# One-core graph-attention block: electing edges by one-hot sums on TensorE, and a reordered first phase

## The chip, the cores and the metric

The program runs on one core of a Trainium2 chip. The metric is its time on the device in microseconds; three runs of the kernel before gave a median of 3215.2 us.

## What is computed

Two GAT layers (4 heads of 256) over 10,000 nodes, then a dense layer, a residual and a gated feed-forward part. The edge list has 10,000 random edges and a self loop for each node.

```python
h = (x @ W).reshape(n, H, C)
al_s = einsum('nhc,hc->nh', h, a_src)   # al_d likewise with a_dst
e = leaky_relu(al_s[src] + al_d[dst], 0.2)
w = exp(e - segment_max(e, dst)[dst])
out = segment_sum(h[src] * (w / segment_sum(w, dst)[dst])[:, :, None], dst)
# x = layernorm(x); twice: relu(gat_conv); then @ Wfc + bfc, + x;
# then layernorm, 8 logits, top 2, gelu(x*p @ W1 + b1) @ W2, + x
```

## The kernel before, in words

Nodes are cut into 79 tiles of 128 rows, two tiles to a pair, 40 pairs (`PAIRS`). There are three phases, each a table of node rows in HBM.

**Phase one** makes `table1`: per tile, normalise (DVE, `a_norm`, a pair at a time), turn with 4 transposes (TensorE, `turn`), split into a high part (ACT, `a_high`) and a low part (DVE, `a_low`), and multiply by W1 in split precision: 3 products x 4 slices of 128 x 3 column thirds = 36 matmuls (`product`). ACT evicts the thirds into `rowa` (`a_evict`), SP stores them. A row has 1024 values and 8 logits; the 8 extra weight columns are made on DVE by `fold`: 8 multiply-and-sum operations for each 128 rows of W1 (`fold1`) and of W2 (`fold2`).

Beside this, phase one **places the edges**. Each edge sits in a [125 x 80] layout. For each target one edge is to be *elected* (it is then handled apart from the rest). DVE and POOL compare each edge with the others in five rounds (`place_repeats(0..4)`, pairs 1 to 5) to set repeats aside, then `place_ballots`; POOL scatters the edge numbers to `elect_dram` by 80 indirect DMAs, and gathers them back by 80 more to see which edge won. `place_counts` (at pair 23, between `a_low(46)` and `a_norm(24)`) waits for those gathers, makes one-hot rows and counts; TensorE sums them over partitions in `totals`, which stands before `turn(48)`. Then come `place_overflow`, `place_lookup`, `place_within`, `place_slots` (to pair 25), 80 indirect scatters of the slots, and a load of `slot_meta`.

**Phase two** (`fast_b`) gathers source rows (`G1`, `HG`), mixes, multiplies by W2 and stores `table2`; **phase three** (`fast_c`) does the same once more with Wfc and the feed-forward part. POOL clears `HG`, `G1` and part of `b2_bc` once `table1` is complete, which gives `cleared`; SP's first loads of phase two wait for it.

Each engine runs its own list in the order in which the code is written, and the lists are tied by semaphores. The order of the DMAs is that of SP's and POOL's lists.

Of the kernel before, what the change touches and what calls it, by code (L numbers as in the profile page):

```python
# [24 lines left out]
COUNT_PAIR = 23  # L25
COUNT_AT = 2 * COUNT_PAIR + 2

# [21 lines left out]
class Space:  # L49

    def __init__(self, nc, start):
        self.nc, self.end = nc, (start + 31) // 32 * 32
# [22 lines left out]
def gnn_ffn_kernel(nc, x, src, dst, w1, as1, ad1, b1, w2, as2, ad2, b2, wfc, bfc, wg, f1, fb1, f2, fb2, out):  # L75
# [20 lines left out]
    FG = FH + EH  # L96
    assert E % EROWS == 0 and EC % BLK == 0 and TILES == 2 * PAIRS - 1 and PAIRS % 2 == 0 and P * 2 == 256
# [8 lines left out]
    with ctx:  # L106
# [46 lines left out]
        AM = agg.take("AM", [P, HEADS, 2 * P])  # L153
        HG = [agg.take(f"HG{b}", [P, 2, 2, ROW]) for b in range(2)]
# [9 lines left out]
        wfc_raw = Space(nc, only_b.end).take("wfc_raw", [P, KH, D])  # L164
        b1_bc = only_b.take("b1_bc", [P, HC])
        b2_bc = only_b.take("b2_bc", [P, ROW])
        rowb = [only_b.take(f"rowb{u}", [P, ROW]) for u in range(2)]
# [11 lines left out]

        phase_a = Space(nc, weights_b.end)  # L180
# [4 lines left out]
        xna = [phase_a.take(f"xna{b}", [P, 2, D]) for b in range(2)]  # L185
        xTa = [phase_a.pair(f"xTa{u}", [P, KD, P]) for u in range(2)]
        rowa = [phase_a.take(f"rowa{u}", [P, ROW]) for u in range(2)]
# [3 lines left out]
        fold_out = phase_a.take("fold_out", [P, C])  # L191
        a_bc = phase_a.take("a_bc", [P, 4, HC])
        dst_i = phase_a.take("dst_i", [P, EC], I32)
        src_i = phase_a.take("src_i", [P, EC], I32)
        edge_id = phase_a.take("edge_id", [P, EC], I32)
        lookup = Space(nc, phase_a.end).take("lookup", [P, BLK, PAIRS])
        others = [phase_a.take(f"others{i}", [P, PROWS, EC], I32) for i in range(2)]
        alike = phase_a.take("alike", [P, PROWS, EC], BF16)
        repeat = phase_a.take("repeat", [P, 2, EC])
        elected = phase_a.take("elected", [P, EC, LANES], I32)  # L200
        ballot = phase_a.take("ballot", [P, EC], I32)
        nobody = phase_a.take("nobody", [P, (ROWS + P) * LANES // P], I32)
        fill = phase_a.take("fill", [P, COLS, 2], I32)
        pairs = phase_a.take("pairs", [P, EC, 2], I32)
# [133 lines left out]
        with nc.Block() as block:  # L338

            @block.sync  # L340
            def _(sp):
# [26 lines left out]
                for j in range(2):  # L368
                    others_load(j)
# [8 lines left out]
                for t in range(TILES):  # L378
                    if t % 2 == 0 and 2 <= t // 2 < EROWS // PROWS:
                        others_load(t // 2)  # L380
# [1521 lines left out]
```

## Time and profile before

| | |
|---|---|
| median of 3 runs (lowest, highest) | 3215.2 us (3211.81, 3219.32) |
| profiled execution, its own time | 3217.63 us |
| its span, first to last instruction | 3215.9 us |
| busy: TensorE, DVE, ACT, POOL | 2860.0, 2194.1, 1340.5, 927.8 us |
| phase one, two, three (about) | 0 to 603, 627 to 1796, 1796 to 3216 us |

The trace is one execution. Times in it are from the start of the span, so a stretch of the program is found by its time and by what runs there.

### The profile page before, as it was taken

Reading aid. Unit: us, or ns where it says so; the run is one execution under the profiler, and the core shown is the slowest. Engines: PE = TensorE matmul, PEld = TensorE weight load, DVE = VectorE, ACT = ScalarE, POOL = GpSimd, SP = SyncE. Lnnn points to the kernel's source line nnn. Section 1 sums busy time; section 2 is a strip of 40 time slices with the busy share of each in tenths; the row PEclk is TensorE's granted clock in tenths of the full one; section 3 lists DMA queues with packets and bytes.
Section 4 is the critical chain, followed back from the end, with each engine's and each line's share of the span. In section 5 each row is a group of like instructions: output and inputs, shape, how many; then the busy total and the mean of one; then the engine's idle time right before and its main releaser. Section 6 shows DMA issues by size and latency. Waiting matters only on the chain. (4 is left out here: it accounts for less than half of the span.)

```text
span 3215.9 us, 49937 instructions
## 1 busy us (share of the span) xinstructions
PE 2860.0 (89%) x17562; PEld 2644.2 (82%) x17563; DVE 2194.1 (68%) x5917; ACT 1340.5 (42%) x2787; POOL 927.8 (29%) x1381
## 2 busy tenths in 40 slices
PE   5899399699999999999999488998998989989987
PEld 5899399599999999999999477777777777777776
DVE  5756275266666666666666377777777877787774
ACT  1222023233333333333333256565565665665653
POOL 1377647210101010101010133433333334333331
PEclk8999799799999999999999699999999999999999
DMA  6444234433333332333231343543544545445431
GB/s 208 136 133 128 60 113 129 158 109 112 106 107 114 112 107 104 116 111 108 103 117 65 124 115 105 140 125 112 139 118 119 146 105 138 126 111 139 120 99 42
DMA packets 153110, 376.25 MB, mean 117 GB/s; under 512 B 37318, under 2 KB 37318, under 8 KB 152847
## 3 DMA queue, kind: packets, MB, share of 16 engines
q1 hardware_dynamic: 87966, 247.71, 22.3%
q0 software_dynamic: 64880, 125.18, 16.3%
q8 instruction: 147, 2.41, 0.3%
q14 instruction: 117, 0.95, 0.1%
HBM read 269.83 MB, written 104.45 MB: 116 GB/s over the span
## 5 line engine op out<-in xcount | busy, mean ns | idle before, releaser
L1719 ACT ACTIVATE hT_hi<-banks 128x512 fp32r<-128x512 f32 x316 | 172.0, 595 | 638.8 <-PE banks L734 638.7
L1389 DVE SCALAR_TENSOR_TENSOR mixed<-banks,small_f,mixed 128x256 f32<-128x256 f32 x632 | 261.6, 476 | 246.5 <-PE banks L725 246.5
L638 PE MATMUL banks<-w_hi,hT_lo 128*128 128x344 f32 x1264 | 328.1, 320 | 0.0
L638 PE MATMUL banks<-w_hi,hT_hi 128*128 128x344 f32 x1264 | 327.0, 320 | 0.0
L638 PE MATMUL banks<-w_lo,hT_hi 128*128 128x344 f32 x1264 | 327.0, 320 | 0.0
L1703 ACT ACTIVATE T<-HG,small_f 128x256 f32<-128x256 f32 x632 | 265.4, 497 | 122.5 <-DVE small_f L1359 119.0
L540 POOL DMA_INDIRECT HG<-table,slot_meta x158 | 158.5, 1003 | 448.5 <-DVE mixed L1381 402.1
L534 POOL DMA_INDIRECT G<-table,slot_meta x80 | 82.7, 1034 | 670.1 <-DVE GS_lo L1343 582.3
L638 PE MATMUL bank<-wfc_hi,hT_hi 128*128 128x512 f32 x632 | 255.8, 405 | 2.7 <-DVE hT_lo L1397 2.0
L1397 DVE SCALAR_TENSOR_TENSOR hT_lo<-banks,hT_hi 128x512 fp32r<-128x512 f32 x316 | 202.1, 681 | 72.0 <-ACT hT_hi L1719 71.9
L638 PE MATMUL bank<-wfc_hi,hT_lo 128*128 128x512 f32 x632 | 248.8, 394 | 0.0
L638 PE MATMUL bank<-wfc_lo,hT_hi 128*128 128x512 f32 x632 | 248.2, 393 | 0.0
L638 PE MATMUL bank<-w_hi,hT_hi 128*128 128x344 f32 x632 | 221.7, 351 | 27.6 <-DVE rowb L1406 26.9
L638 PEld LDWEIGHTS banks<-w_hi,hT_hi 128*128 128x128 f32 x1264 | 224.4, 189 | 3.7
L638 PE MATMUL banks<-f_hi,gT_hi 128*128 128x512 f32 x316 | 133.6, 423 | 103.1 <-DVE gT_lo L1221 53.2
L638 PEld LDWEIGHTS banks<-w_lo,hT_hi 128*128 128x128 f32 x1264 | 223.3, 188 | 0.0
L638 PEld LDWEIGHTS banks<-w_hi,hT_lo 128*128 128x128 f32 x1264 | 222.7, 188 | 0.0
L638 PE MATMUL bank<-w_lo,hT_hi 128*128 128x344 f32 x632 | 202.1, 320 | 0.0
L638 PE MATMUL bank<-w_hi,hT_lo 128*128 128x344 f32 x632 | 201.7, 319 | 0.0
L1646 ACT COPY rowa<-bank 128x344 f32<-128x344 f32 x79 | 35.3, 447 | 372.9 <-PE banks L638 361.1
L563 POOL TENSOR_SCALAR stat_c<-stat_c 128x1 f32<-128x1 f32 x79 | 15.1, 191 | 554.8 <-DVE stat_c L1526 552.1
L638 PEld LDWEIGHTS banks<-f_hi,gT_hi 128*128 128x128 f32 x316 | 60.2, 191 | 139.3 <-DVE ffn_v L1544 66.6
(244 smaller groups left out, 7847.0 us busy)
## 6 DMA issues: line engine op xcount, KB each, us to landing
HG<-table SPq DMA_DIRECT2D x78, 1032.0 KB
table<-rowa SPq DMA_DIRECT2D x79, 516.0 KB, 3.3
table<-rowb SPq DMA_DIRECT2D x79, 516.0 KB, 3.4
x<-bfc_bc POOLq DMA_DIRECT2D x79, 256.0 KB, 3.7
x<-fb_twice POOLq DMA_DIRECT2D x79, 256.0 KB, 6.6
xa<-in_x SPq DMA_DIRECT2D x39, 512.0 KB, 4.9
x<-in_x SPq DMA_DIRECT2D x78, 256.0 KB, 3.3
out<-outb SPq DMA_DIRECT2D x78, 256.0 KB, 2.2
```

The costliest lines, as they stand in the source:

```text
L534: pool.indirect_dma_start(out=G1[s.b][:, :], out_offset=None, in_=table, in_offset=bass.IndirectOffsetOnAxis(ap=index[2], axis=0), bounds_ ...
L540: pool.indirect_dma_start(out=HG[s.b][:, u, 1, :], out_offset=None, in_=table, in_offset=bass.IndirectOffsetOnAxis(ap=index[u], axis=0), b ...
L563: pool.tensor_scalar(a, a, EPS, 0.5, ALU.add, ALU.mult).then_inc(c_root, 1)
L638: ins = pe.matmul(o, l[:, k, :], r[:, k, a:z], start=(k == 0 and i == 0), stop=(k == last and i == 2), skip_group_check=True)
L1389: v.scalar_tensor_tensor(mixed[u][:, cols], bank[banks + h // 2][:, (h % 2) * C:(h % 2 + 1) * C], m.rden[:, u, h:h + 1], mixed[u][:, cols] ...
L1397: v.scalar_tensor_tensor(lo[:, ks, :].rearrange("p k n -> p (k n)"), bank[3 + half], 0.0, hi[:, ks, :].rearrange("p k n -> p (k n)").bitca ...
L1646: act.copy(rowa[u][:, i * W3:(i + 1) * W3], bank[2 + 3 * u + i][:, 0:W3]).then_inc(h1_out, 1)
L1703: act.activation(T0[u][:, cols], HG[s.b][:, u, 1, cols], ACT.Copy, scale=small[s.b].Wn[:, u, 1, h:h + 1]).then_inc(t0_done, 1)
L1719: act.activation(hT[u][0][:, 4 * half:4 * half + 4, :].rearrange("p k n -> p (k n)"), bank[3 + half], ACT.Relu).then_inc(relu_hi, 1)
```

## The change

What it does, part by part:

- **Flags by one-hot sums.** `elect_dram` is loaded whole, by one contiguous DMA, as [128 x 79 x 4]. The winner's edge number now codes row and column (`row * 128 + column`); DVE takes them apart (`place_winners`, pair 17), writes one-hot rows and columns for a quarter of the tiles at a time (`place_hot`, pairs 17 to 20), and TensorE multiplies them, 20 matmuls a quarter (`flags`, pairs 18 to 21); the sum, [125 x 80], is 1 where an edge won (`place_won`).
- **Weights of the logits of layer one** come from TensorE: W1 is turned by 32 transposes, ACT copies them out, and 32 matmuls of two columns take the place of `fold1`. The first product is done third by third, with those 32 before the last third.
- **Repeats**: the five comparisons are merged by an elementwise maximum and reduced once; the counts are halved by additions.
- **Loads in order of use**: the edge list after W1, W2 in eight pieces from pair 4 on, the biases later, and `b1`, `b2` and the first two pairs of `table1` at pair 38. `fold2` does 8 operations a pair (pairs 6 to 13), with the split of W2 right behind.
- **Clearing** goes to DVE, at pairs 31 to 33, and only the halves that need it. For that the buffers of phase one have moved.
- Placing: counts at pair 22, totals 23, lookups 24 and 25, within 26, slots 27.

```diff
@@ SP
-                sp.dma_start(w2_raw[:, :, 0:HC], w2.rearrange("(k p) n -> p k n", p=P)).then_inc(w2_in, 16)
...
+                        if 0 <= q - 4 < KH:
+                            k = q - 4
+                            wait(sp, w2_in[k % 2], 16 * (k // 2))
+                            sp.dma_start(w2_raw[:, k, 0:HC], w2[k * P:(k + 1) * P, :]).then_inc(w2_in[k % 2], 16)
...
+                        if q == PAIRS - 2:
+                            sp.wait_ge(cleared, 1)
+                            sp.dma_start(b1_bc[:, :], b1.partition_broadcast(P)).then_inc(bias_in, 16)
+                            sp.dma_start(b2_bc[:, 0:HC], b2.partition_broadcast(P)).then_inc(bias_in, 16)
...
+                            for early_pair in range(2):
+                                load_h(pair_of(early_pair, 0), table1)
@@ POOL
-                for c in range(EC):
-                    pool.indirect_dma_start(
-                        out=elected[0:EROWS, c, :], out_offset=None, in_=elect_dram.rearrange("(r l) k -> r (l k)", l=LANES),
...
+                pool.dma_start(elected[:, :, :], elect_dram[0:ROWS * LANES, :].rearrange("(p t l) k -> p t (l k)", p=P, l=LANES)
+                               ).then_inc(elected_in, 16)
...
-                for b in range(2):
-                    pool.memset(HG[b][:, :, :, :], 0.0)
-                    pool.memset(G1[b][:, :], 0.0)
-                pool.memset(b2_bc[:, HC:ROW], 0.0).then_inc(cleared, 1)
@@ PE
+                def beside(q):
+                    if 0 <= q - FLAG_PAIR - 1 < FLAG_PARTS or q == TOTAL_PAIR:
+                        pe.wait_ge(xTa_hi, 2 * q + 1)
+                        pe.wait_ge(xTa_lo, 2 * q + 1)
+                    if 0 <= q - FLAG_PAIR - 1 < FLAG_PARTS:
+                        flags(q - FLAG_PAIR - 1)
...
+                def flags(i):
+                    lo, hi = i * FLAG_TILES, min(TILES, (i + 1) * FLAG_TILES)
+                    pe.wait_ge(hot_ready, i + 1)
+                    for t in range(lo, hi):
+                        ins = pe.matmul(flag_ps[0:EROWS, :], row_hot[:, t - lo, :], col_hot[:, t - lo, :], start=(t == lo),
+                                        stop=(t == hi - 1))
+                    ins.then_inc(flagged, 1)
...
+                def weights_of_logits():
+                    pe.wait_ge(w1_copied, 2 * KD)
+                    pe.wait_ge(a_copied, 1)
+                    for k in range(KD):
+                        for c in range(KH):
+                            ins = pe.matmul(logit_ps[:, k, :, c // 2], w1_turned[:, k * KH + c, :], a_col[:, :, c],
+                                            start=(c % 2 == 0), stop=(c % 2 == 1))
...
-                    if t + 1 < TILES:
-                        if t + 1 == COUNT_AT:
-                            totals(t + 1)
+                    if t + 1 < TILES:
+                        if t % 2:
+                            beside_read(t // 2)
                         turn(t + 1)
+                    if t % 2 == 0:
+                        beside(t // 2)
                     product(t)
@@ DVE
                 for q in range(1, PAIRS):
                     a_low(2 * q)
-                    if q == COUNT_PAIR:
-                        place_counts()
+                    if 0 <= q - FLAG_PAIR - 1 < FLAG_PARTS:
+                        place_won(q - FLAG_PAIR - 1)
...
                     if q + 1 < PAIRS:
                         a_norm(q + 1)
...
+                    if q == FLAG_PAIR:
+                        place_winners()
+                    if FLAG_PAIR <= q < FLAG_PAIR + FLAG_PARTS:
+                        place_hot(q - FLAG_PAIR)
```

TensorE, the start of phase one (`w_raw` is W1, `w_turned` its transposes, `xna` the normalised pair). Before, all three thirds of a slice go together:

```order
L650 MATMUL banks<-ident,xna_121 128x128 x8
L638 MATMUL bank<-w_hi,xTa_hi 128x344
L638 MATMUL banks<-w_hi,xTa_hi 128x344 x2
L638 MATMUL bank<-w_lo,xTa_hi 128x344
L638 MATMUL banks<-w_lo,xTa_hi 128x344 x2
```

After:

```order
L736 MATMUL bank<-ident,w_raw 128x128 x4
L736 MATMUL banks<-ident,w_raw 128x128 x4
L765 MATMUL banks<-ident,a_row 128x16
L684 MATMUL banks<-ident,xna_146 128x128 x4
L736 MATMUL banks<-ident,w_raw 128x128 x4
L736 MATMUL bank<-ident,w_raw 128x128 x4
L736 MATMUL banks<-ident,w_raw 128x128 x8
L736 MATMUL bank<-ident,w_raw 128x128 x4
L736 MATMUL banks<-ident,w_raw 128x128 x4
L684 MATMUL banks<-ident,xna_146 128x128 x4
```

The 32 transposes of W1 now stand ahead of the first product; the row `L744 MATMUL banks<-a_col,w_turned 128x2 x32` follows 24 product matmuls later.

DVE where the election is read. Before, at pair 23, in front of the next pair's normalisation:

```order
L1221 TENSOR_TENSOR xTa_lo<-banks,xTa_hi 128x512 x2
L1063 CAST ef<-edge_id 125x80
L1064 TENSOR_REDUCE ef<-elected 125x80
L1066 TENSOR_TENSOR ef<-ef 125x80
L1068 TENSOR_SCALAR ef<-ef 125x80
L1070 TENSOR_TENSOR ef<-ef 125x80
L1072 TENSOR_SCALAR ef<-ef 125x80
L1075 TENSOR_TENSOR onehot_p<-ef,iota_q 125x3200
L1078 TENSOR_REDUCE count_b<-onehot_p 125x200
```

After, at pairs 17 and 18:

```order
L1367 TENSOR_TENSOR xTa_lo<-banks,xTa_hi 128x512
L1162 TENSOR_REDUCE winner<-elected 128x79
L1164 TENSOR_SCALAR winner<-winner 128x79
L1165 TENSOR_SCALAR winner<-winner 128x79
L1167 CAST winner_f<-winner 128x158
L1174 TENSOR_TENSOR row_hot<-winner_f,iota_e 128x2500
L1174 TENSOR_TENSOR col_hot<-winner_f,iota_pair 128x1600
L1367 TENSOR_TENSOR xTa_lo<-banks,xTa_hi 128x512
L1183 COPY ef<-banks 125x80
```

The read of `elected` moved six pairs ahead and behind the normalisation; the read of TensorE's sum (`L1183`) stands in front of one.

POOL from the votes to phase two. Before:

```order
L495 DMA elect<-edge_id,ballot 40960x1 x80
L501 DMA elected<-elect,dst_i 125x4 x80
L509 DMA slots<-pairs,slot_idx 25600x2 x80
L514 DMA slot_meta<-slots 128x400
L521 MEMSET HG_85 128x4128
L522 MEMSET G_0_87 128x1032
L521 MEMSET HG_86 128x4128
L522 MEMSET G_1_88 128x1032
```

After:

```order
L541 DMA elect<-edge_id,ballot 40960x1 x80
L546 DMA elected<-elect 128x316
L552 DMA slots<-pairs,slot_idx 25600x2 x80
L557 DMA slot_meta<-slots 128x400
L354 TENSOR_LOAD ov_start
```

80 gathers became one load, and the four large clears left POOL's list.

## Rows read from the trace of the kernel before

**Rows 1.** Busy time by stretch: all engines (x instructions), granted clock, DMA share, GB/s.
```profile
349.80:412.90 63.10, 9.51 (x46) 9.03 (x47) 24.90 (x70) 1.70 (x4) 27.36 (x22) 0.57 0.08 10
602.80:626.30 23.50, 0.00 (x0) 0.00 (x0) 0.62 (x2) 1.15 (x4) 14.90 (x11) 0.58 0.45 167
660.00:1796.00 1136.00, 1108.53 (x7232) 1082.31 (x7230) 766.39 (x2043) 362.57 (x920) 109.17 (x110) 1.00 0.30 105
1796.00:3216.00 1420.00, 1222.88 (x7042) 1041.52 (x7042) 1057.16 (x2741) 821.94 (x1503) 486.57 (x988) 0.97 0.44 119
```

**Rows 2.** TensorE's waits, 0 to 720 us: total, times, longest.
```profile
PE banks L670 <- DVE prior_b L1085: 48.9, 1, 48.9
PE banks L693 <- ACT AM L1670: 25.3, 1, 25.3
```

**Rows 3.** Timeline of ACT: a W1 split, first eviction of tiles 0, 12, 46, 47, 78.
```profile
15.24 1.05 ACT L1651 CAST w_hi<-w_raw 128x1032 fp32r<-128x1032 f32 x1 [2.43 <-DVE w_raw L1184]
...
38.77 0.45 ACT L1646 COPY rowa<-bank 128x344 f32<-128x344 f32 x1 [3.48 <-PE banks L638]
...
142.03 0.45 ACT L1646 COPY rowa<-bank 128x344 f32<-128x344 f32 x1 [12.64 <-PE banks L638]
...
349.77 0.45 ACT L1646 COPY rowa<-bank 128x344 f32<-128x344 f32 x1 [4.50 <-PE banks L638]
...
412.92 0.45 ACT L1646 COPY rowa<-bank 128x344 f32<-128x344 f32 x1 [6.74 <-PE banks L638]
...
602.79 0.45 ACT L1646 COPY rowa<-bank 128x344 f32<-128x344 f32 x1 [4.50 <-PE banks L638]
```

**Rows 4.** Timeline of DVE: first fold; third normalisation to low part; a late low part.
```profile
11.51 0.43 DVE L1184 CUSTOM_DVE_ANT_0 fold_out<-w_raw,a_bc 128x256 f32<-128x256 f32 x1
...
57.50 1.29 DVE L1197 BATCH_NORM_STATS2 stat_a<-xa 128x6 f32<-128x512 f32 x2 [14.16 <-DMA xa<-in_x]
...
62.13 0.69 DVE L1221 TENSOR_TENSOR xTa_lo<-banks,xTa_hi 128x512 fp32r<-128x512 f32 x1
...
568.24 0.69 DVE L1221 TENSOR_TENSOR xTa_lo<-banks,xTa_hi 128x512 fp32r<-128x512 f32 x1 [5.39 <-ACT xTa_hi L1634]
```

**Rows 5.** POOL's votes and gathers, by line: ns min/median/max, first and last start.
```profile
L495 POOL DMA_INDIRECT elect<-edge_id,ballot x80: 1186/1190/1434, 132.0 to 253.9; - x80
L501 POOL DMA_INDIRECT elected<-elect,dst_i x80: 1254/1258/1502, 257.6 to 382.3; - x80
```

**Rows 6.** DVE's groups of instructions by form, 0 to 640 us.
```profile
L1184 DVE CUSTOM_DVE_ANT_0 fold_out<-w_raw,a_bc 128x256 f32<-128x256 f32 x96 | 40.6, 423 | 2.7
L1034 DVE TENSOR_REDUCE repeat<-alike 125x80 f32<-125x2000 bf16 x5 | 20.3, 4055 | 10.7 <-POOL alike L486 10.7
...
L1031 DVE TENSOR_TENSOR alike<-others,dst_i 125x2000 bf16<-125x2000 int32 x5 | 11.2, 2232 | 0.0
...
L1075 DVE TENSOR_TENSOR onehot_p<-ef,iota_q 125x3200 bf16<-125x3200 f32 x1 | 3.5, 3493 | 0.0
```

**Rows 7.** Timeline of TensorE: float32 matmuls of few columns, at either clock.
```profile
632.54 0.99 PE L708 MATMUL bank<-small_f,ohT 128*128 128x8 f32 x4 [2.10 <-DVE small_f L1319]
...
803.14 0.51 PE L708 MATMUL bank<-small_f,ohT 128*128 128x8 f32 x4
803.50 0.40 PE L638 MATMUL bank<-w_hi,hT_hi 128*128 128x344 f32 x1
```

**Rows 8.** Timeline of POOL and ACT between phases one and two.
```profile
606.82 3.53 POOL L521 MEMSET HG<- 128x4128 f32 x1 [43.53 <-DMA table<-rowa]
...
617.74 1.06 POOL L534 DMA_INDIRECT G<-table,slot_meta  x1 [2.06 <-issue]
...
626.29 1.70 ACT L1670 ACTIVATE AM<-NM,G 128x256 f32<-128x256 f32 x4 [22.35 <-DMA G<-table,slot_meta]
```

**Rows 9.** DMA issues, 590 to 640 and 700 to 900 us: median us to landing.
```profile
G<-table,slot_meta POOLq DMA_INDIRECT x3, 8.5
...
G<-table,slot_meta POOLq DMA_INDIRECT x7, 4.0
```

More of the change, by code:

```diff
@@ L184, in gnn_ffn_kernel @@
         xa = [phase_a.take(f"xa{b}", [P, 2, D]) for b in range(2)]
[L185 to L187 removed]
+        fold_out = phase_a.take("fold_out", [P, C])
         stat_a = phase_a.take("stat_a", [P, 2, 6])
@@ new lines, in gnn_ffn_kernel @@
+        a_bc = placement.take("a_bc", [P, 2, HC])
+        lookup = Space(nc, placement.end).take("lookup", [P, BLK, PAIRS])
+        halves = Space(nc, placement.end).take("halves", [P, NBLK, BLK // 2, PAIRS], BF16)
+        row_hot = Space(nc, placement.end).take("row_hot", [P, FLAG_TILES, EROWS], BF16)
+        others = [placement.take(f"others{i}", [P, PROWS, EC], I32) for i in range(2)]
+        col_hot = Space(nc, placement.end).take("col_hot", [P, FLAG_TILES, EC], BF16)
+        alike = placement.take("alike", [P, PROWS, EC], BF16)
@@ new lines, in gnn_ffn_kernel @@
+        alike_any = placement.take("alike_any", [P, PROWS, EC], BF16)
+        iota_e = placement.take("iota_e", [P, EROWS])
+        ones = placement.take("ones", [P, P])
+        earlier = placement.take("earlier", [P, BLK, BLK], BF16)
+        count_b = placement.take("count_b", [P, NBLK, PAIRS])
+        repeat = placement.take("repeat", [P, EC])
+        ballot = placement.take("ballot", [P, EC], I32)
+        iota_q = placement.take("iota_q", [P, PAIRS])
+        assert placement.end <= only_b.start
@@ new lines, in gnn_ffn_kernel @@
+        turned = Space(nc, only_b.start)
+        xna = [turned.take(f"xna{b}", [P, 2, D]) for b in range(2)]
+        xTa = [turned.pair(f"xTa{u}", [P, KD, P]) for u in range(2)]
+        assert turned.end <= biases
+        listed = Space(nc, biases)
+        ef = listed.take("ef", [P, 14, EC])
+        ei = listed.take("ei", [P, 4, EC], I32)
+        elected = listed.take("elected", [P, TILES, LANES], I32)
+        dst_i = listed.take("dst_i", [P, EC], I32)
+        src_i = listed.take("src_i", [P, EC], I32)
@@ new lines, in gnn_ffn_kernel @@
+        edge_id = listed.take("edge_id", [P, EC], I32)
+        assert listed.end <= biases_end
+        stored = Space(nc, biases_end)
+        rowa = [stored.take(f"rowa{u}", [P, ROW]) for u in range(2)]
+        pairs = stored.take("pairs", [P, EC, 2], I32)
+        slot_idx = stored.take("slot_idx", [P, EC], I32)
+        fill = stored.take("fill", [P, COLS, 2], I32)
+        prior_b = stored.take("prior_b", [P, NBLK + 1, PAIRS])
+        base_q = stored.take("base_q", [P, 3, PAIRS])
+        scan = stored.take("scan", [P, 2, PAIRS])
```

371 lines of the change are left out of this document (236 added, 135 removed).

## The prediction

> **What bounds the kernel now.** I cut the span into stretches first. Phases two and three, from 660 us on [rows 1], take 2556 of 3216 us, TensorE is busy 98% and 86% of them, and the change gives them the same instructions: they stand on both sides. All that can move lies in the first 660 us. There I read TensorE's waits [rows 2]: one of 48.9 us in the middle and one of 25.3 us at the end of phase one are the longest. To turn waits into lost time I took the evictions [rows 3], one per tile. Between tiles 12 and 46 they run without a hole: 207.74 us / 34 = 6.11 us a tile, TensorE's own pace. Against it:
> - tile 0 is evicted at 38.77; tile 12 at 142.03, which is 103.3 us for 12 tiles worth 73.3: 30.0 lost;
> - tile 46 to 47 takes 63.15: 57.0 lost;
> - from tile 78 (602.79) to the first mask of phase two (626.29) [rows 8] are 23.5 us in which TensorE does nothing [rows 1].
>
> In phase one the rule is therefore: a tile costs 6.11, and whatever keeps the next tile's parts away longer is lost.
>
> **The middle, 57.0 us.** The gathers of the election start at 257.6 and the last at 382.3 [rows 5]; DVE stands in front of them at pair 23, ahead of the normalisation that TensorE needs, and then counts. With one load instead, is the winner there when DVE asks? I count tile by tile after the change, with tile 0 evicted at 33 (below). DVE comes to the extras of pair 5 about 2.3 us behind the eviction of tile 9 (a turn 0.4, ACT's part 0.6, its own low part 0.69 [rows 4] and the hops between), at 33 + 55 + 2.3 = 90. It merges (at most 2.2, as the comparison of as many elements), reduces (4.1) [rows 6], and makes ballots in a dozen short operations, some 1.6: 98. The votes are unchanged: 132.0 to the first gather at 257.6, 125.6 us [rows 5]. So they have landed at 99 + 126 = 225, and the contiguous load, of 160 KB, is bounded by the landings of the 528 KB gathers, 4.0 and 8.5 [rows 9]: 229 to 234. DVE asks behind the low part of tile 35: 33 + 33 x 6.11 + 2.3 = 237. The margin is 3 to 8 us, whatever tile 0 does, since both sides move with it. I take no wait. The 57.0 go.
>
> What comes instead on TensorE: 79 flag matmuls of 80 bf16 columns, in four quarters. No row has a bf16 matmul. Lower bound: hidden weight loads, 30 ns each, 2.4 us in all. Upper: the float32 pass of 8 columns, which takes a quarter of 803.50 - 803.14 = 0.09 us [rows 7]: 7.1 us. I take 0.075, 6 us. The Trainium skill (TensorE: Matmul & The Clock Gate, Back-to-back issue gap) gives about 81 ns a matmul for a sustained stream of 128 columns with its weight loads; by it the sum would be 6.4 us.
>
> DVE now waits for each quarter in front of a normalisation (`place_won`), with the normalisation (57.50 to 62.13, 4.6 us [rows 4]), low part and one-hots queued behind it, and TensorE's next turn waits for those. After a turn (0.4) and 20 matmuls (1.5) the flag is ready at 1.9; won 2.4, normalised 7.0, low part 7.7. TensorE ends its product at 7.6 and turns to 8.0. So it just fits: 0 to 1 us a quarter, I take 0.3. With the totals' two matmuls and its like wait (0.6) the middle costs 6 + 1.2 + 0.6 = 8 us.
>
> Can DVE hold it? It has 5.4 us of idle time in one of the two gaps of a pair, at the plain pace [rows 4]. Extras per pair: comparison and merge 2.2 + 2.2; eight folds 8 x 0.5 = 4.0 and a W2 split of about 1.2; one-hots of 4100 elements at 3.49 per 3200, 4.5 [rows 6]. All are under 5.4, save pair 5 (2.2 + 4.1 + 1.6 + 2.4 = 10.3) which is once, where about 9.3 are free: 1 us at most, I take 0.5. The clears are hidden in the same gap, at pairs 31 to 33. The former repeat rounds, 2.2 + 2.1 wait for POOL + 4.1 [rows 6], were what held pairs 1 to 5 above 12.2.
>
> **The start.** Two things were lost: the third pair's input landed late (14.16 us of DVE waiting [rows 4], since W2's 4 MB stood ahead of it), and those repeat rounds. Both go: 30.0. Then tile 0 itself. Before, 4 x 8 folds from 11.51 on [rows 4] pace the first product. After: W1's first slice has landed by about 8 us, and ACT becomes the pace: per slice a split (1.05 [rows 3]) and two copies of a turned half (0.6 each), 4 x 2.25, with 3 us of waiting between the first slice and the second: W1's halves are all copied at 19, DVE's last low part is there at 19, and TensorE, after turns of about 0.25 each at the low clock, starts product matmuls at 18. 24 of them: 3.8 us at the high level, 6.9 at the low one. The logit weights: 32 float32 matmuls, two passes each, 64 x 0.09 = 5.8 us; at the low clock the row at 632.54 has four passes in 0.99, so 64 x 0.22 = 14 [rows 7]. One round to ACT and DVE 0.9, the last third 1.9. Sum at the high level from 19.5 on: 19.5 + 5.0 (ramp) + 5.8 + 0.9 + 1.9 = 33.1; at the low level 19.5 + 6.9 + 14 + 0.9 + 3.4 = 44.7. In rows the engine has the low clock after idle stretches (0.57 and 0.58 granted [rows 1]) and the high one when it is fed; here it is fed from about 11 us on, so I take 33: 5.7 gained, with bounds of 8 gained and 6 lost. POOL's new iota is hidden behind the first input's landing.
>
> **The end of phase one.** Stays: last store landed 606.82, 4.0 behind the eviction. Goes: four clears and a small one, 606.82 to 615.7, and part of the 2.06 us to the first gather [rows 8]. The first two pairs' own rows and the biases were requested just ahead of that gather, which landed in 8.5 where an undisturbed one takes 4.0 [rows 9]. After: 4.0 + 1.5 + 4.3 = 9.8 in place of 23.5: 13.7; if the gather still takes 8.5, 9.5. I take 13. Slots must be ready too: `place_slots` at pair 27 ends at about 33 + 8 + 53 x 6.11 + 7 = 372, its 80 scatters take as long as the votes did, so the table of slots is there at 500; phase one ends at 33.2 + 78 x 6.11 + 8.5 = 518. 18 us to spare. The early loads at pair 38 (3 MB) share the DMAs with a store that has 6 us of slack.
>
> **Sum.** 57.0 + 30.0 + 5.7 - 8.5 + 13 = 97. The profiled execution took 3217.6 (span 3215.9), 2.4 above the median. 3215.2 - 97 = 3118 us.
>
> **The rivals.**
> - *A: the quarters cost more.* The wait for flags, then normalisation, then low part is on the edge (7.7 against 8.0). If a hop costs 1 to 3 us more, or clocks fall in the start, 5 to 15 us are lost again: 3123 to 3133. For it: the calculation has no slack. Against: the plain pace has 5.39 idle on DVE. Chance 0.14.
> - *B: the winner is late.* The margin is 3 to 8 us and TensorE has another 3 behind it. If the vote lands 20 us later than I count, DVE waits at pair 17 in front of everything: 3118 + 10 to 25 = 3128 to 3143. For it: the thin margin. Against: 80 votes at a steady 1190 ns. Chance 0.08.
> - *C: the gather at the boundary stays slow.* The feed-forward weights are now requested the moment that `table1` is complete, together with the gathers: 8.5 us or more instead of 4.0 [rows 9], 5 to 8 lost: 3123 to 3126. For it: those requests were there before as well, behind three others, and the gather took 8.5. Against: 3 MB that stood ahead of it are gone. The Trainium skill (DMA: Bandwidth & Descriptors, Issuing engines are not separate DMA queues) says that transfers of SP and POOL run on the same 16 engines and interleave, which is this mechanism. Chance 0.12.
> - *D: slower than before.* The load of `elect_dram`, behind the votes, would have to come later than 237 + 3 + 97 = 337 us, so that the wait at pair 17 exceeds everything gained; with 60 us more than that, 3275. What could do it is that votes slow down, for they now run beside W2's pieces and the folds: 1.5 us a vote would have to become 2.9. Against: before, votes ran beside folds at 1190 ns with no exception above 1434 [rows 5]. Chance 0.02.
> - *E: the other parts don't pay.* DVE stays the pace of the first pairs, or tile 0 comes at 45 as at the low clock: 12 more, 3130. Chance 0.06.
> - *F: more than counted*, below 3107: phases two and three drift less than I think, no rows speak for it. Chance 0.03.
>
> **How the numbers follow.** My forecast holds 0.55, from 3107 to 3122, C 0.12. The range takes in A, the mild part of B, and E: 3104 to 3138. About 6 us are what a measurement can tell from no change (0.2%). Slower is D: 0.02. Same needs that all but 6 us is lost: 0.01. Faster: 0.97.
>
> **What would show it.** In the changed profile: the first eviction at about 33 and an eviction every 6.11 us from there, save at pairs 18 to 21 and 23 (about 2 more each); no wait of TensorE above 5 us between 20 and 515 us; the wait of DVE for `elected` absent; the last eviction at 518; the first mask 10 us behind it; phases two and three as long as before, 2590 us from the first mask on. The forecast fails if DVE waits for `elected`, if DVE's idle time vanishes in pairs 6 to 21, if slots are ready later than 518, or if the low clock holds through the logit weights.

## The result, and the profile after

The changed kernel takes 3114.3 us (median of 4 runs, 3113.3 to 3118.5), the kernel before, on the same chip, 3214.9 (3211.8 to 3219.3). The ratio is 0.969, with a 95% interval from 0.967 to 0.971: 100.6 us faster, where 97 were forecast. The profiled execution took 3115.05, with a span of 3113.3 against 3215.9.

The evictions, one per tile, show phase one at once. Timeline of ACT after: the first eviction of tiles 0, 1 and 78, and the first mask.

```profile
36.13 0.45 ACT L1821 COPY rowa<-bank 128x344 f32<-128x344 f32 x1 [4.18 <-PE banks L672]
...
42.73 0.45 ACT L1821 COPY rowa<-bank 128x344 f32<-128x344 f32 x1 [4.97 <-PE banks L672]
...
518.84 0.45 ACT L1821 COPY rowa<-bank 128x344 f32<-128x344 f32 x1 [4.51 <-PE banks L672]
...
528.15 1.70 ACT L1862 ACTIVATE AM<-NM,G 128x256 f32<-128x256 f32 x4 [8.17 <-DMA G<-table,slot_meta]
```

Between tile 1 and tile 77 every step (the time from one tile's first eviction to the next tile's) is 6.11 us, save 7.3 in front of tiles 36, 38, 40 and 42 and 6.54 in front of tile 46. Both long holes of [rows 3] are gone. TensorE's waits after, 0 to 620 us (total, times, longest), say the same: what stands there in place of 48.9 and 25.3 [rows 2] is the boundary and the very start.

```profile
PE banks L790 <- ACT AM L1862: 11.1, 1, 11.1
PE bank L736 <- DMA w_raw<-in_L_gnn_W: 8.1, 1, 8.1
PE banks L831 <- DVE mixed L1564: 2.3, 1, 2.3
```

The middle. Timeline of DVE after, pairs 17 and 18: low part, first reading of the winners, the two one-hots, low part, flags, and the low part behind the next normalisation. Below it POOL's load of the winners, and TensorE in the same stretch: a turn, a quarter of the flags, the next product, the next turn.

```profile
240.28 0.69 DVE L1367 TENSOR_TENSOR xTa_lo<-banks,xTa_hi 128x512 fp32r<-128x512 f32 x1 [0.83 <-ACT xTa_hi L1809]
240.89 0.47 DVE L1162 TENSOR_REDUCE winner<-elected 128x79 int32<-128x316 int32 x1
...
242.02 2.76 DVE L1174 TENSOR_TENSOR row_hot<-winner_f,iota_e 128x2500 bf16<-128x2500 f32 x1
244.70 1.82 DVE L1174 TENSOR_TENSOR col_hot<-winner_f,iota_pair 128x1600 bf16<-128x1600 f32 x1
246.44 0.68 DVE L1367 TENSOR_TENSOR xTa_lo<-banks,xTa_hi 128x512 fp32r<-128x512 f32 x1
252.42 0.24 DVE L1183 COPY ef<-banks 125x80 f32<-125x80 f32 x1 [5.30 <-PE banks L724]
...
257.20 0.68 DVE L1367 TENSOR_TENSOR xTa_lo<-banks,xTa_hi 128x512 fp32r<-128x512 f32 x1
```

```profile
228.54 0.62 POOL L546 DMA_DIRECT2D elected<-elect  x1 [2.02 <-DMA elect<-edge_id,ballot]
```

```profile
250.65 0.60 PE L684 MATMUL banks<-ident,xna 128*128 128x128 f32 x4
251.08 1.30 PE L724 MATMUL banks<-col_hot,row_hot 128*125 128x80 bf16 x20
252.21 0.40 PE L672 MATMUL bank<-w_hi,xTa_hi 128*128 128x344 f32 x1
...
257.95 0.60 PE L684 MATMUL banks<-ident,xna 128*128 128x128 f32 x4
```

DVE reads the winners with no wait ahead of it. POOL had issued the load at 228.5 and it landed in 4.0, at 232.5: 8.4 us before it is asked for. Twenty flag matmuls take 252.21 - 251.08 = 1.13 us, 57 ns each. The flags, the normalisation and the low part (257.20 + 0.68) end just as TensorE turns again (257.95).

The boundary. Timeline of POOL after: the load of the slots' table, and the first gather of phase two.

```profile
494.88 0.61 POOL L557 DMA_DIRECT2D slot_meta<-slots  x1 [2.02 <-DMA slots<-pairs,slot_idx]
523.54 1.05 POOL L568 DMA_INDIRECT G<-table,slot_meta  x1 [28.05 <-DMA table<-rowa]
```

The slots' table is asked for 24 us ahead of the last eviction and lands in 3.7 us. The gather starts 4.70 behind that eviction (14.95 before, [rows 3, 8]) and the mask 4.61 behind the gather (8.55 before).

The start is the one place that looks different from the forecast. Busy time by stretch after (columns as in [rows 1]); from 20.61 to 31.7 us TensorE works on the logit weights:

```profile
20.00:22.00 2.00, 2.00 (x19) 2.00 (x18) 1.69 (x12) 0.00 (x0) 0.00 (x0) 1.00 0.37 148
22.00:23.00 1.00, 1.00 (x12) 1.00 (x11) 0.89 (x4) 0.00 (x0) 0.00 (x0) 1.00 0.29 120
23.00:24.00 1.00, 1.00 (x9) 1.00 (x8) 0.55 (x2) 0.00 (x0) 0.00 (x0) 0.69 0.34 144
24.00:25.00 1.00, 1.00 (x7) 1.00 (x6) 0.00 (x0) 0.00 (x0) 0.00 (x0) 0.50 0.32 136
...
36.00:37.00 1.00, 1.00 (x6) 1.00 (x5) 0.00 (x0) 0.87 (x3) 0.42 (x1) 0.50 0.00 0
37.00:38.00 1.00, 1.00 (x8) 1.00 (x8) 0.20 (x1) 0.77 (x2) 0.00 (x0) 0.99 0.03 8
```

TensorE is busy all the time, and yet its granted clock goes from 1.00 (2.4 GHz) to 0.50 (1.2 GHz). The logit weights are 64 passes, two for each matmul: the 26 up to 23.4 us took 0.107 us each, those behind them 0.21.

Where the 102.6 us of span went, from these rows and those of before:

| stretch | before | after | gained | forecast |
|---|---|---|---|---|
| start to tile 0 | 38.77 | 36.13 | 2.6 | 5.7 |
| tile 0 to tile 12 | 103.3 | 73.9 | 29.4 | 30.0 |
| tile 12 to tile 78 | 460.8 | 408.8 | 52.0 | 48.5 |
| tile 78 to the first mask | 23.5 | 9.3 | 14.2 | 13 |
| first mask to the end | 2589.6 | 2585.2 | 4.5 | 0 |

### The profile page after: what moved, and what is told of

Same layout as the page of the kernel before. It is cut to its first block and busy times, and to the rows that moved or that the text cites. A ratio compares the mean times of both kernels' runs of the same rounds, so it can differ in the third digit from the quotient of the medians.

```text
span 3113.3 us, 50118 instructions
## 1 busy us (share of the span) xinstructions
PE 2863.2 (92%) x17738; PEld 2650.7 (85%) x17739; DVE 2186.5 (70%) x5871; ACT 1343.6 (43%) x2797; POOL 812.9 (26%) x1298
## 5 line engine op out<-in xcount | busy, mean ns | idle before, releaser
L1518 DVE SCALAR_TENSOR_TENSOR GS_lo<-G,small_f,GS_hi 128x256 fp32r<-128x256 f32 x320 | 133.9, 481 | 54.4 <-ACT GS_hi L1887 54.4
```

What stands on the lines that cost most here:

```text
L1518: v.scalar_tensor_tensor(GS[1][:, cols], G1[s.b][:, cols], small[s.b].w1[:, h:h + 1], GS[0][:, cols].bitcast(F32), ALU.mult, ALU.subtract) ...
```

## The experiments

All are timed beside the kernel before on the same chip, whose medians there were 3215.0, 3215.8 and 3216.5 us. The changed kernel itself was timed twice, at 3114.3 and, in run 6, at 3117.3 us, so medians are told apart only beyond some 3 us; what an edit costs is read from its own stretch of the trace. "Tile 0", "tile 12" and so on are the times of their first evictions in the profiled execution.

**1. The simple cure of the middle: read the gathered winners four pairs later.**

```diff
@@ kernel before
-COUNT_PAIR = 23
+COUNT_PAIR = 27
```

> The kernel before, with the reading of the gathered winners four pairs later (pair 27 in place of 23) and nothing else. The 80 gathers of the election stay on POOL, from 257.6 to 382.3 us. DVE then asks for them at about tile 54, near 399 us, so the wait of 48.9 us on TensorE goes. Theory: this takes the stall away but not its cause. The 80 scatters of the slots start at about 455 us and take 118.5, so the table of slots is in at about 578 where the last eviction is now at about 547: the first gather of phase two waits for it, the first mask stands at about 587 instead of 626.3, and of the 57 us some 40 are kept: 3175 us. Rival: removing the wait by itself is worth the whole 57: 3158 us, with the first mask at 570.

Measured: 3174.8 us (3171.5 to 3182.2), ratio 0.987 (0.985 to 0.990), 40 us gained. The sum was right, two of its terms were not: the last eviction came 10 us later than expected, and the slots were there some 10 us earlier. Timeline of ACT, then of DVE, TensorE and POOL in this kernel:

```profile
398.16 0.45 ACT L1646 COPY rowa<-bank 128x344 f32<-128x344 f32 x1 [4.45 <-PE banks L638]
415.80 0.45 ACT L1646 COPY rowa<-bank 128x344 f32<-128x344 f32 x1 [6.58 <-PE banks L638]
...
556.80 0.45 ACT L1646 COPY rowa<-bank 128x344 f32<-128x344 f32 x1 [4.50 <-PE banks L638]
...
585.17 1.70 ACT L1670 ACTIVATE AM<-NM,G 128x256 f32<-128x256 f32 x4 [27.22 <-DMA G<-table,slot_meta]
```

```profile
389.87 3.49 DVE L1075 TENSOR_TENSOR onehot_p<-ef,iota_q 125x3200 bf16<-125x3200 f32 x1
393.40 6.82 DVE L1078 TENSOR_REDUCE count_b<-onehot_p 125x200 f32<-125x3200 bf16 x1
```

```profile
401.70 0.65 PE L670 MATMUL banks<-prior_b,tri 125*128 125x40 f32 x2 [3.57 <-DVE prior_b L1085]
...
407.51 1.09 PE L650 MATMUL banks<-ident,xna 128*128 128x128 f32 x4 [4.74 <-issue]
```

```profile
565.01 0.63 POOL L514 DMA_DIRECT2D slot_meta<-slots  x1 [2.01 <-DMA slots<-pairs,slot_idx]
565.63 3.57 POOL L521 MEMSET HG<- 128x4128 f32 x1
```

No one waits for the gathers, and still 17.64 - 6.11 = 11.5 us are lost at tile 55: the counting itself, 3.49 and 6.82 us in one piece in front of a normalisation. TensorE waits 3.57 us for the counts and 4.74 for the normalisation queued behind them, and its granted clock, which fell in the wait, is 0.50 until 411 us: the turn that would have started at 398.0 starts at 407.5 (9.5 us), and turn and product take 2.0 longer. So of the 57.0 us of before 45.5 were the wait and 11.5 what DVE's counting cost TensorE; the changed kernel, which halves the counts by additions and spreads them over pairs, earned both. And the slots come late: their table is asked for at 565.01, 8.2 us behind the last eviction, so the boundary takes 28.4 us in place of 23.5. No run tried the gathers, read late, inside the changed kernel, which would tell what the one-hot sums themselves are worth. An estimate: its votes are through at 228, 80 gathers at 1.58 us apiece [rows 5] would last to 354, and with the 176.7 us that run 1 takes from the reading (388.3) to the slots' table (565.0) that table would be asked for at 531, behind the last eviction at 519.

**2. The boundary: loads late again, or clears back on POOL.**

```diff
@@ run 2a
-                            sp.dma_start(b1_bc[:, :], b1.partition_broadcast(P)).then_inc(bias_in, 16)
-                            sp.dma_start(b2_bc[:, 0:HC], b2.partition_broadcast(P)).then_inc(bias_in, 16)
...
-                            for early_pair in range(2):
-                                load_h(pair_of(early_pair, 0), table1)
...
                 wait_table(stored1)
+                load_h(pair_of(0, 0), table1)
+                sp.dma_start(b1_bc[:, :], b1.partition_broadcast(P)).then_inc(bias_in, 16)
+                sp.dma_start(b2_bc[:, 0:HC], b2.partition_broadcast(P)).then_inc(bias_in, 16)
+                load_h(pair_of(1, 0), table1)
@@ run 2b: POOL, once the table is stored
+                for b in range(2):
+                    pool.memset(HG[b][:, :, 1, :], 0.0)
+                    pool.memset(G1[b][:, :], 0.0)
```

In run 2b DVE's own clears are left out, and SP's early loads no longer wait for them.

> The changed kernel, with the two broadcast biases and the first two pairs' own rows requested again when the whole table is stored, ahead of the first gather, as the kernel before does. The clears stay in DVE's idle time. Theory: what made the first gather land in 8.5 us and not in 4.0 were these 3 MB, so its landing goes back to about 8.5 and from the last eviction to the first mask are 13 to 15 us instead of 9.3: 4 to 5 us more, 3119 us. Rival C of the prediction, turned round: the feed-forward weights set the gather's landing and not these loads; then the gather stays near its 4.6 to 6.3 us and the time at 3114 to 3115.

> The changed kernel, with the four clears of the gathers' halves and the small one back on POOL, behind the last store and ahead of the first gather; the loads keep their early place. Theory: the clears took 8.9 us of the kernel before's boundary one after the other, and about 5 of them were in series in front of the gather (the table is complete 4.0 us behind the last eviction, then the clears, then the gather): the first mask stands 18 us behind the last eviction instead of 9.3, so 9 us more, 3123 us. Rival: the clears lay beside the transfers that the gather was waiting for anyway, and cost less than 3 us: 3114 to 3117. With the run that has the loads late, the two edits should add up to the 14.2 us by which the boundary became shorter.

Measured: 3119.7 us (3117.0 to 3123.0) and 3123.4 (3121.5 to 3126.0). From the last eviction to the first mask are 13.75 us with the loads late and 15.64 with the clears on POOL, against 9.31: 4.4 and 6.3 more. DMA issues in the stretch (median us to landing), first of the changed kernel, then with the loads late:

```profile
G<-table,slot_meta POOLq DMA_INDIRECT x2, 5.5
```

```profile
G<-table,slot_meta POOLq DMA_INDIRECT x2, 9.5
```

The 3 MB of own rows and biases are what made the gather slow, as run 2a expected. Rival C of the prediction, that the feed-forward weights would hold it up, falls: in the changed kernel they are in flight beside it, and the first gather still lands within 4.61 us of its start. The two edits add up to 10.8 of 14.2 us. What is left fits the size of the clears: on POOL those of before take 3.53 us apiece [rows 8], in run 2b, with half the columns, 1.8.

```profile
521.65 1.82 POOL L561 MEMSET HG<- 128x2064 f32 x1 [26.49 <-DMA table<-rowa]
```

I had put the mask 18 us behind the eviction, as if the clears were still the old ones; shrunk, they take 5.4 us. The median is 9 higher than that of the changed kernel, but the span of the profiled execution 6.4: the runs of one kernel differ by more than what lies between the two.

**3. The logit weights between wide matmuls.**

```diff
@@ first_product, thirds 0 and 1
-                            weights_of_logits()
...
+                                for n, (l, r) in enumerate(((0, 0), (0, 1), (1, 0))):
+                                    if i == 1:
+                                        for g in range(3 * (k * 3 + n) - (k * 3 + n) // 3, min(32, 3 * (k * 3 + n + 1) - (k * 3 + n + 1) // 3)):
+                                            logit_weight(g)
+                                    ins = pe.matmul(bank[2 + i][:, 0:W3], xTa[0][l][:, k, :],
```

> The changed kernel, with the 32 matmuls of the logit weights no longer in one row between the second and last third of the first product, but two or three behind each of the twelve matmuls of the second third. The same operations with the same operands. In the changed kernel the granted clock fell from 1.00 to 0.50 some 2.5 us after the 2-column matmuls began, they took 11.1 us, and the last third ran at 0.287 us a matmul. Theory: the clock fell because of what TensorE does in that stretch, not how long it is busy; with wide matmuls between them it holds its high level, the logit weights cost 5.8 and the last third 1.9: tile 0 is evicted at about 29 instead of 36.1, 7 us gained, 3107 us. Rival: the clock falls just the same, or the small matmuls cost their 0.17 us each in any case: tile 0 at 35 to 37, 3113 to 3115 us.

Measured: 3117.2 us (3112.8 to 3126.7), tile 0 at 37.03. My theory falls. Busy time by stretch of this kernel:

```profile
16.00:19.00 3.00, 2.73 (x21) 2.47 (x20) 2.77 (x4) 1.21 (x3) 0.00 (x0) 1.00 0.31 131
19.00:20.00 1.00, 1.00 (x9) 1.00 (x9) 0.86 (x7) 0.00 (x0) 0.00 (x0) 0.86 0.29 120
20.00:33.00 13.00, 13.00 (x58) 12.82 (x57) 2.32 (x11) 0.18 (x1) 0.00 (x0) 0.50 0.26 108
```

With 344-column matmuls between the small ones the clock fell all the same, and 3.7 us earlier than in the changed kernel's first trace.

**4. The start: W2 whole and early, the repeats in rounds, and both.**

```diff
@@ run 4a, SP ahead of the third pair's input
+                sp.dma_start(w2_raw[:, :, 0:HC], w2.rearrange("(k p) n -> p k n", p=P)).then_inc(w2_in[0], 16)
@@ run 4b, DVE, in each of five pairs, after POOL's filter
+                    v.tensor_reduce((part if j else repeat)[0:R, :], alike[0:R, :, :].rearrange("p r c -> p c r"), AX.X,
+                                    ALU.max).then_inc(alike_read, 1)
```

> The changed kernel, with W2 requested whole (4 MB, one transfer) ahead of the third pair's input, as the kernel before does, in place of eight slices one pair apart. W2 is still split where the changed kernel splits it. Theory: this order was what made the third pair's input late (14.16 us of waiting of DVE before), so a wait of DVE for that input of about 8 to 14 us comes back near 50 us, and of the 30 us that the first 12 tiles had lost, 10 to 13 return: 3124 to 3128 us. Rival: with W1's halves turned on TensorE the first tiles come later than the transfer ends anyway, and only the input's landing moves, hidden: under 4 us, 3114 to 3118.

> The changed kernel, with the search for repeats in the form of the kernel before: each of five rounds compares, waits for POOL's filter in place, reduces and merges within one pair, where the changed kernel compares in one pair, merges in the next and reduces once. Theory: these rounds held pairs 1 to 5 at about 14.5 us each instead of 12.2 (comparison 2.2, wait for POOL 2.1, reduction 4.1, against 5.4 of idle time): 10 to 13 us more by tile 12 and the evictions of pairs 1 to 5 above 12.2, 3124 to 3128 us. Rival: the two idle gaps of a pair hide the rounds now that the input comes in time, and the whole loss of the first tiles came from the late input: under 4 us, 3114 to 3118. With the run that requests W2 whole, the two losses should add up to about 24 of the 30 us.

> The changed kernel with both earlier edits at once: W2 requested whole ahead of the third pair's input, and the search for repeats in five rounds of one pair each. Alone, the first cost 10.7 us between tiles 0 and 12 (84.6 in place of 73.9) and the second 14.3 (88.2). Theory: the two losses stand at different pairs (the input at pair 1, the rounds from pair 3 on, since at pair 1 the late input hides a round) and nearly add up, to 22 to 30 us: 96 to 104 us for the 12 tiles, as the 103.3 of the kernel before, and 3138 to 3146 us in all. Rival: they overlap, so that the two together cost hardly more than the dearer one, under 18 us: 3130 to 3134, and then something else of the change earned the rest of the 30 us.

Measured:

| kernel | time | tile 0 | tile 12 | between | more than after |
|---|---|---|---|---|---|
| changed | 3114.3 | 36.13 | 110.04 | 73.9 | |
| W2 whole | 3128.1 (3123.0 to 3131.5) | 34.03 | 118.59 | 84.6 | 10.7 |
| rounds | 3132.7 (3128.4 to 3133.8) | 34.42 | 122.63 | 88.2 | 14.3 |
| both | 3141.9 (3138.4 to 3143.2) | 36.36 | 136.04 | 99.7 | 25.8 |
| before | 3214.9 | 38.77 | 142.03 | 103.3 | 29.4 |

Both named causes are real, they add up (10.7 + 14.3 = 25.0 against 25.8), and they explain 25.8 of 29.4 us. The third pair's input with W2 whole, timeline of DVE, is [rows 4] again (TensorE waits 8.9 us for it, and its granted clock is 0.50 from 51.8 to 58.7 us, in that wait and behind it); below it a round of the second kernel:

```profile
51.22 1.28 DVE L1340 BATCH_NORM_STATS2 stat_a<-xa 128x6 f32<-128x512 f32 x2 [14.83 <-DMA xa<-in_x]
```

```profile
71.93 2.23 DVE L1145 TENSOR_TENSOR alike<-others,dst_i 125x2000 bf16<-125x2000 int32 x1
76.30 4.03 DVE L1148 TENSOR_REDUCE alike_any<-alike 125x80 f32<-125x2000 bf16 x1 [2.13 <-POOL alike L533]
```

The rest stands between tiles 0 and 1: 11.21 us before, 6.48 in the run with both, so 4.7, of which the other steps take back 1.1. TensorE before, the turns behind tiles 0 and 1:

```profile
40.88 1.11 PE L650 MATMUL banks<-ident,xna 128*128 128x128 f32 x4 [2.15 <-DVE xna L1217]
...
49.78 0.60 PE L650 MATMUL banks<-ident,xna 128*128 128x128 f32 x4
```

TensorE waited 2.15 us for DVE, and a turn and a product took 8.9 us in place of 6.11, since the granted clock was 0.50 from 36.7 to 46.9. With the changed start that low level lies in tile 0. So 2.8 of the 29.4 us were not saved but moved into the term of tile 0.

**5. The margin of the election: ask two pairs earlier.**

```diff
-FLAG_PAIR = 17
+FLAG_PAIR = 15
```

> The changed kernel, with everything that follows the election two pairs earlier (the first reading of the elected edges at pair 15 in place of 17). The votes do not move. Theory: DVE asks 24.4 us earlier, at 216.5, and the load lands at 232.5, so it waits 16 us at pair 15. Its idle time in a pair (5.4 us) and TensorE's lead of about 3 absorb some of it: TensorE waits 10 to 13 us there, 3124 to 3127 us. That would show that the wait is free at pair 17 by a margin of 8.4 us and not for want of anything that waits, and that the 45 us of the kernel before were this. Rival: the elected edges are not on TensorE's path at all, since the one-hots and the flags come a pair later: no wait above 3 us, 3114 to 3116.

Measured: 3135.1 us (3133.2 to 3138.5), dearer than either side expected. Timeline of DVE, then of ACT:

```profile
233.61 0.48 DVE L1162 TENSOR_REDUCE winner<-elected 128x79 int32<-128x316 int32 x1 [18.13 <-DMA elected<-elect]
```

```profile
224.01 0.45 ACT L1821 COPY rowa<-bank 128x344 f32<-128x344 f32 x1 [4.46 <-PE banks L672]
250.06 0.45 ACT L1821 COPY rowa<-bank 128x344 f32<-128x344 f32 x1 [24.41 <-PE banks L672]
```

DVE's wait is 18.1, and the hole 26.05 - 6.11 - 1.2 (a quarter of flags) = 18.7 us. That looks as if nothing were absorbed, but TensorE's own row says otherwise:

```profile
239.95 2.32 PE L724 MATMUL banks<-col_hot,row_hot 128*125 128x80 bf16 x20 [15.54 <-DVE xTa_lo L1367]
```

It waited 15.5 us: 2.6 were absorbed, as in the changed kernel the low part ends at 247.1 and TensorE needs it from 251.08 on. The other 3.1 us are the clock, which fell to 0.50 in the wait and stayed there until about 246.5: the flags took 2.12 us in place of 1.13, and the product from 242.07 to 249.86 took 7.8 in place of 5.74. So the election is on TensorE's path, by a margin of 8.4 us ahead of the reading and some 3 behind it, as rival B had it, and a wait beyond that costs more than what is left of it. Expectation and rival both left the clock out.

**6. The clock: half the logit weights, and early work on TensorE.**

```diff
@@ run 6a
-                        for c in range(KH):
+                        for c in range(0, KH, 2):
@@ run 6b, ahead of TensorE's first transposes
+                for _ in range(14):
+                    pe.transpose(bank[7][:, 0:P], ident[:, :], ident[:, :])
```

Run 6a leaves out every second matmul of the logit weights, so its logits are other numbers; what follows has the same sizes.

> The changed kernel with half of the 32 matmuls of the logit weights left out (each head's sum takes only the first of its two halves of 128 channels, so the logits are other numbers; all that follows has the same sizes). Theory 1: these matmuls bring the clock down, so with 16 of them it stays high in this stretch, or falls later. Theory 2: the fall comes at 23 to 26 us whatever TensorE does then. By both, 32 passes at the high level take 2.8 us and end at 23.4, the last third is mostly through at 25.9, and tile 0 is evicted near 27. They differ behind it: by theory 2 the low level lies in tile 1 (from 23 to 26 on until 34 to 37), which then takes 10 to 12 us in place of 6.5, so tile 12 comes only 3 to 6 us earlier than 108 to 110; by theory 1 tile 1 takes 6.1 and tile 12 comes at 100. In all 3108 to 3112 us by theory 2, 3104 to 3107 by theory 1.

> The changed kernel, with 14 transposes of the identity matrix into an unused bank on TensorE ahead of its first transposes, at about 5 to 8 us, where it was idle. Nothing else is changed and nothing reads them. In each execution so far the granted clock fell to 0.50 once in the first product or before it (from 19.9 to 25.7 us with the changed kernel's start, at 36.0 and 36.8 with the start of before) and came back 10 to 17 us later. Theory: the fall comes a certain way into TensorE's work, so with work from 5 us on it falls and comes back some 3 us sooner, its first transposes take 0.15 us instead of 0.21, and tile 0 is evicted at 32 to 35 us instead of 36.1: 3111 to 3114 us. Rival: when it falls has nothing to do with 3 us of work at the start; tile 0 stays within 34 to 37 as in the runs before, 3113 to 3117 us.

> The changed kernel as it is, once more, next to the one with the early transposes: how far one execution's start stands from another's. Expected: tile 0 between 33.9 and 36.2 us, tile 12 at 108 to 110, 3112 to 3117 us.

> The changed kernel with 14 transposes of the identity matrix on TensorE ahead of its first work, once more. Its first result was 3111.9 us, 2.4 below that of the changed kernel from another chip. If the early work is worth something, it is 1 to 3 us below the changed kernel next to it; if its first result was chance, both stand within 1 us, and the clock falls at the same time in both.

Measured: half the logit weights 3109.7 us (3104.2 to 3110.8); the changed kernel again 3117.3 (3112.1 to 3119.9); with early work 3111.9 (3108.6 to 3119.4) and, beside the changed kernel, 3114.7 (3109.6 to 3116.5). When the granted clock first fell, and when it rose again, in every profiled execution, worked out from their windows of a microsecond (us):

| profiled kernel | falls | rises | low for | tile 0 |
|---|---|---|---|---|
| changed | 23.4 | 37.0 | 13.6 | 36.13 |
| changed, again | 23.8 | 34.1 | 10.2 | 33.77 |
| loads late | 25.4 | 35.7 | 10.2 | 33.93 |
| clears on POOL | 23.0 | 36.7 | 13.6 | 34.55 |
| logit weights mixed | 19.7 | 36.8 | 17.1 | 37.03 |
| early work | 24.5 | 34.7 | 10.2 | 34.59 |
| early work, again | 22.6 | 36.2 | 13.7 | 34.81 |
| W2 whole | 24.5 | 34.8 | 10.3 | 34.03 |
| rounds | 24.5 | 34.7 | 10.2 | 34.42 |
| both | 23.3 | 37.0 | 13.7 | 36.36 |
| two pairs earlier | 24.7 | 34.9 | 10.2 | 34.74 |
| half the logit weights | 24.6 | 28.0 | 3.4 | 26.94 |
| before | 36.7 | 46.9 | 10.2 | 38.77 |
| run 1 | 36.0 | 46.2 | 10.2 | 38.21 |

Early work does nothing that can be seen: tile 0 stands within the others, and 2.6 us between the two medians are less than the spread of either. That the fall comes a certain way into TensorE's work is not borne out. Half the logit weights hold neither of my theories whole. The fall was not put off: it came at 24.6, when the last of these matmuls (19.59 + 3.63 = 23.2) was through, which speaks against the first. But the low level lasted 3.4 us and not 10 to 17, and tile 1 took 6.74 us, which the second did not expect. In each row with the changed start the level rises 4 to 6 us after TensorE has left the small matmuls for the wide ones of the last third and of tile 1 (which begin at 32.32 in the changed kernel and at 23.81 here). One would like to say that these matmuls do not bring the low level on but prolong it. The last two rows speak against that: in the kernel before and in run 1, with no such matmuls at all, the clock fell in the last slice of tile 0, behind a wait of 3.05 us for DVE, and the level was low for the same 10.2 us. What decides when it falls, and how long it stays low, remains open.

Tile 0 was 6.8 to 9.2 us earlier in this run, tile 12 only 3.9 to 6.2. Timeline of ACT in this kernel, tiles 6 to 9:

```profile
65.82 0.45 ACT L1821 COPY rowa<-bank 128x344 f32<-128x344 f32 x1 [6.03 <-DMA table<-rowa]
70.38 0.45 ACT L1821 COPY rowa<-bank 128x344 f32<-128x344 f32 x1 [2.93 <-PE banks L672]
80.72 0.45 ACT L1821 COPY rowa<-bank 128x344 f32<-128x344 f32 x1 [8.71 <-DMA table<-rowa]
82.62 0.45 ACT L1821 COPY rowa<-bank 128x344 f32<-128x344 f32 x1 [0.27 <-PE banks L672]
```

ACT waits for stores, and DVE for the lists of `others` (7.8 us in two waits from 40 to 115 us): with tile 0 at 26.9 the transfers of pairs 3 to 6 are the next bound, and some 3 us of what the start gives are lost by tile 12.

## Why the prediction was right, point by point

- **The middle, 57.0 us.** Right, and the count for the winner held: the last vote began at 225.3 (votes landed at 225 forecast), the load landed at 232.5 (229 to 234) and was asked for at 240.9 (237). Only the reason was incomplete: 45.5 us were the wait, and 11.5 what DVE's counting in one piece cost, 2.0 of them by the clock that falls while TensorE waits (run 1); the prediction never named either as a term of its own.
- **Flags on TensorE and DVE's waits for them, 8.5 us.** Mis-sized: 4 x 1.2 + 0.4 = 5.2. A flag matmul took 0.057 us, not 0.075, DVE's chain fitted without the 0.3 a quarter, and pair 5 cost nothing where I took 0.5. My lower bound of 0.030 is shown by no row. The Trainium skill (TensorE: Matmul & The Clock Gate, Back-to-back issue gap) would have made it 0.081 for 128 columns; the trace shows 0.057 for 80. Rival A, built on the edge of 7.7 against 8.0, did not happen: at the place shown the low part ends 0.1 us ahead of the turn.
- **The start, 30.0 us.** 29.4, of which the two causes named give 25.8 (10.7 and 14.3 alone). That the sum comes so near is in part luck: the rest is a short wait and the low clock of tile 1, which the prediction did not see and which moved into tile 0 (run 4).
- **Tile 0, 5.7 us.** The one term whose mechanism went wrong: 2.6. The logit weights began at 20.6, where the sum has 24.5 (products started at 16.2 and not 18, and ran at the high level at once), but the logit weights took 11.1 us where I took 5.8 (14 was my bound), and the last third 3.6 where I took 1.9, since the clock was at its low level from 23.4 to 37.0. The sentence that failed is "it is fed from about 11 us on, so I take 33": being fed did not keep the high level. The early begin gave back 3.9 of those 7.0 us. And half the logit weights, all at the high level, took 3.6 us, so even there the 64 passes would have cost 7 and not 5.8. Over eleven profiled executions with the full logit weights and the changed start tile 0 stood between 33.8 and 37.0.
- **The boundary, 13 us.** 14.2: the start of the gather came 10.3 nearer to the last eviction (8.9 of clears, the rest what stood between store, clears and gather), and its landing took 3.9 less. The gather's landing was the loads' doing (run 2), as I took it.
- **Phases two and three, 0.** 4.5 us came out shorter in this one pair of traces. From the first mask to the end the changed kernel and its variants took 2580.6 to 2591.0 us, the kernel before and run 1 took 2589.6 and 2589.2, so the 4.5 are within what executions differ by. The instructions are the same; what can be seen to differ are single hiccups in phase three. Its masks follow each other by 33.7 us, but here and there by 36 to 37; timeline of ACT after:

```profile
2655.85 1.69 ACT L1862 ACTIVATE AM<-NM,G 128x256 f32<-128x256 f32 x4
2689.52 1.69 ACT L1862 ACTIVATE AM<-NM,G 128x256 f32<-128x256 f32 x4
2725.61 1.69 ACT L1862 ACTIVATE AM<-NM,G 128x256 f32<-128x256 f32 x4
```

The profiled execution of before had two of them, this one one, the changed kernel's second one none, others one or two, at places that differ. They are part of what spreads the runs of one kernel over 5 to 10 us, and no part of the change.
- **The sum, 97 against 100.6.** The range held, but against the 102.6 us of the two traces the terms missed in both directions: tile 0 by 3.1 and the start by 0.6 too much, the middle by 3.5, the boundary by 1.2 and phases two and three by 4.5 too little. In the total they cancel in part, and that is luck.
- **The signs that the prediction gave.** The last eviction at 518.8 (518), no wait of TensorE above 5 us in between, no wait of DVE for the winners and the mask 9.3 behind the eviction (10) came as told. The first eviction did not come at about 33, the steps at pairs 18 to 21 were 1.2 longer and not about 2, and the low clock held through most of the logit weights, which the prediction had named as a way to fail. It cost only what tile 0 lost.

Run by run the pieces carry the result. Put back, W2, rounds, loads and clears cost 10.7, 14.3, 4.4 and 6.3 us in their own stretches of the traces; the medians are 13.9, 18.5, 5.4 and 9.1 above 3114.3, and what they have beyond the stretches is not accounted for. The cheap repair of the middle alone gave 40. No version was found that beats the changed kernel by more than the runs spread.

## What to carry to other kernels

A long wait of the busiest engine can hide work in the same place: take the wait away in thought and ask what the waiting engine does next, in one piece, before it feeds the other again. Turn waits into a pace per tile, since the distance of one eviction from the next shows every loss, also those that no wait row names. Read a wait on the engine that is the bottleneck and not on the one that asks: DVE's 18.1 us were 15.5 on TensorE. And count what comes behind it, since here each long wait of TensorE left its next 3 to 7 us of work at the low clock.

## What the runs showed of the hardware

- TensorE's granted clock fell to 0.50 near the start of each profiled execution, with the changed start at 19.7 to 25.4 us and while the engine was busy 100%. It stayed there 10 to 17 us with 64 passes of two float32 columns, 3.4 with 32, and 10.2 with none in the kernel before. A pass took about 0.107 us at the high level (26 in 2.79 us in the changed kernel) and 0.21 at the low one (9 in 1.92 us in the changed kernel, from 27.75 on).
- While the record says 1.00, the first transposes of the changed kernel, from 8.14 to 12.8 us, took 0.21 to 0.25 us each, and those behind them 0.15. Later four of the same transposes took 0.36 us at the high level (257.95 to 258.31) and 0.71 at the low one (35.89 to 36.60), 0.09 and 0.18 each. So the first microseconds are slower than the granted clock tells; why is not shown.
- Behind a wait of 15.5 us (run 5) TensorE's granted clock was 0.50 from 239.95 to about 246.5 us, which cost 3.1 us.
- A bf16 matmul of 80 columns took 57 ns from one to the next, its own weight load included.
- Own rows and biases of 3 MB in flight made the first gathers land in 9.5 us in place of 5.5. The Trainium skill (DMA: Bandwidth & Descriptors, Issuing engines are not separate DMA queues) says that transfers of different engines interleave on the same 16; by that rule, this agrees.
